# Audio attention of a four-layer kernel: four heads at a time on tiles of TensorE

### Which function is being tuned?

```python
# 16 heads of 16 features, T = 256 queries, 256 keys
a = layer_norm(ctx, gamma, beta)
Q, K, V = x @ Wq.T, a @ Wk.T, a @ Wv.T          # split into heads
scores = einsum('bhtd,bhsd->bhts', Q, K) * 16 ** -0.5
attn = softmax(where(mask, scores, -inf), -1)
out = einsum('bhts,bhsd->bhtd', attn, V)
x = x + tanh(gate) * (out @ Wo.T)
```

### What does the change do?

A group is one batch and four heads, one out of each quadrant of 32 partitions; there are 16 groups. The four score products of a round use row tiles (32 rows each), with full float32 in place of the three split products, and write to four banks; the four value products of a round use column tiles (32 columns each). Each quadrant holds an even and an odd head: keys and values are kept twice, once with the odd and once with the even heads zeroed, written when they are projected, and the projections of values now come before those of keys. The queries carry the scale with its sign reversed, so VectorE takes a row minimum that serves as the bias of the exponential. A product with a block of ones gives the sums, and the value product is divided by them after each pair of groups; GpSimd's scaling is gone. Copies of the turned weights are shared between ScalarE and VectorE. The output projection and the residual add of a batch run inside the loop, which is unrolled. Some buffers of the recurrent layer trade places. The core of it, removed blocks cut:

```diff
+        VM = KV1[:, :, :].rearrange("p k (m d) -> p k m d", m=TILES)
+        VMH = KV1[:, :, :].rearrange("p k (m h q d) -> p k m h q d", m=TILES, q=2, d=D1)
         W1L = sb("W1L", [P, 4, C, E])
         BFC2 = sb("BFC2", [P, E])
...
-            RI1 = sb("RI1", [P, 2, 2], F32, scope)
+            P1 = sb("P1", [P, 2, 4, 2, T], F32, scope)
+            PT1 = sb("PT1", [P, 2, 4, 2, T], F32, scope)
+            XT1 = sb("XT1", [P, C, NTOK], F32, scope)
+            AOT = sb("AOT", [P, C, NTOK], F32, scope)
+            RC1 = sb("RC1", [P, T], F32, scope)
+            NM1 = sb("NM1", [P, 2, 4, 2], F32, scope)
             GT = sb("GT", [P, 1], F32, scope)
-            CARRY = sb("CARRY", [P, 1], F32, scope)
-        P1 = P1R[:, :].rearrange("p (n k t) -> p n k t", n=4, k=2)
...
+        KM = [slot(i).rearrange("p (c t) -> p c t", c=C) for i in (2, 7)]
+        XNC = VM[:, 1, :, :]
...
-
-            return j % 2
...
@@ -536,13 +526,13 @@
                     turn(pe, XNC, c, hf, LOW)
             def audio_keys(q):
-                if q == 0:
+                pe.wait_ge(v1_ready, q + 1)
+                proj(4 + q, W1L[:, 1, :, :].rearrange("p c e -> p (c e)"), 0, AT, q % 2, q // 2).then_inc(k1_proj, 1)
+            def audio_values(pair):
+                if pair == 0:
                     pe.wait_ge(ld_w1l, 16)
...
+                    pe.wait_ge(at_ready, 4)
                 rows(4 + pair, W1L[:, 2, :, :].rearrange("p c e -> p (c e)"), AT, pair).then_inc(v1_proj, 1)
             def bias_products(a, bank):
@@ -613,9 +603,10 @@
                     bias_products(0, 3)
                 if li == 0:
                     context_rows()
+                    pe.wait_ge(g_ready, 4)
+                    for pair in range(4):
+                        audio_values(pair)
                     for q in range(4):
-                        if q == 0:
-                            pe.wait_ge(g_ready, 4)
                         audio_keys(q)
                 for n, k in enumerate((0, 1, 2, 3, 4, 5, "bonus", 6, 7)):
@@ -642,9 +633,7 @@
                         last.then_inc(coef_sum, 1)
                 if li == 0:
                     pe.wait_ge(coef_ready, 1)
...
+                    pe.wait_ge(k1_out, 4)
                 if li == 1:
                     bias_products(1, 7)
@@ -686,79 +675,91 @@
...
@@ -686,79 +675,91 @@
                         pe.wait_ge(fk_sq, 4 * (li + 1))
                         rows(4 + pair, WRK[:, FV:FV + 512], KK2, pair).then_inc(fv_ready, 1)
...
+            def group_scores(n):
+                b, c, par = GROUPS[n]
+                pe.wait_ge(q1_out, (0, 2, 1, 3).index(2 * c + b // 2) + 1)
+                if n:
+                    pe.wait_ge(sc_masked, 8 * n)
                 for tt in range(2):
...
+                    for g in range(4):
+                        rows_ = slice(32 * g, 32 * g + 32)
+                        last = nc.tensor.matmul(banks[g][:, tt * T:(tt + 1) * T],
+                                                Q1[rows_, c, (2 * b + tt) * P:(2 * b + tt + 1) * P],
+                                                KM[par][rows_, c, b * T:(b + 1) * T], start=True, stop=True,
+                                                tile_position=(32 * g, 0))
                 last.then_inc(sc_ready, 1)
...
+            def unit_turn(n, g):
+                pe.wait_ge(p1_ready, 4 * n + g + 1)
+                before = 2 * n + g // 2
+                if before:
+                    pe.wait_ge(pt_dve if g % 2 else pt_act, before)
                 for ss in range(2):
                     for tt in range(2):
-                        last = nc.tensor.transpose(banks[2 + g_par(j)][:, ss * T + tt * P:ss * T + (tt + 1) * P],
-                                                   P1[:, j % 4, tt, ss * P:(ss + 1) * P], IDENT)
+                        last = nc.tensor.transpose(banks[4 + g % 2][:, ss * T + tt * P:ss * T + (tt + 1) * P],
+                                                   P1[:, n % 2, g, tt, ss * P:(ss + 1) * P], IDENT)
                 last.then_inc(p1_turned, 1)
...
+            def group_values(n):
+                b, c, par = GROUPS[n]
+                k, bank = n // 2, banks[6 + n // 2 % 2]
+                pe.wait_ge(pt_act, 2 * n + 2)
+                pe.wait_ge(pt_dve, 2 * n + 2)
+                if par == 0:
+                    if k >= 2:
+                        pe.wait_ge(ao_ready, k - 1)
+                    if c == 1 and b:
+                        pe.wait_ge(x_sum, 8 + b)
                 for ss in range(2):
...
+                    for what in range(2):
+                        for g in range(4):
+                            rows_ = slice(32 * g, 32 * g + 32)
+                            w = ONES[:, par, :, :] if what else VM[:, par, 2 * b + ss, c * P + 32 * g:c * P + 32 * g + 32]
+                            last = nc.tensor.matmul(bank[rows_, what * T:(what + 1) * T], w, PT1[:, n % 2, g, ss, :],
+                                                    start=(par == 0 and ss == 0 and what == 0),
+                                                    stop=(par == 1 and ss == 1), skip_group_check=True,
+                                                    tile_position=(0, 32 * g))
                 last.then_inc(pv_done, 1)
+            def audio_out(b):
+                pe.wait_ge(ao_ready, 2 * b + 2)
+                rows(7, W1L[:, 3, :, :].rearrange("p c e -> p (c e)"),
+                     AOT[:, :, :].rearrange("p c (b t) -> p (c b) t", b=B), b).then_inc(out1_ready, 1)
             def audio():
                 pe.wait_ge(fr_th, 4)
                 for c, hf in TURN_ORDER:
                     pe.wait_ge(x_sum, 6 + 2 * hf)
                     turn(pe, X, c, hf, LOW)
-                pe.wait_ge(xt_ready, 4)
-                for q in range(4):
+                for q in QUARTERS:
+                    if q % 2 == 0:
+                        pe.wait_ge(xt_ready, 2 if q == 0 else 4)
+                    if q == 2:
+                        pe.wait_ge(xt_ready, 4)
                     proj(4 + q, W1L[:, 0, :, :].rearrange("p c e -> p (c e)"), 0,
                          XT1[:, :, :].rearrange("p c (b t) -> p (c b) t", b=B), q % 2, q // 2).then_inc(q1_proj, 1)
...
+                pe.wait_ge(xt_ready, 4)
+                pe.wait_ge(ones_set, 4)
+                N = len(GROUPS)
+                for it in range(N + 3):
+                    if 1 <= it <= N:
+                        if it == 1:
+                            pe.wait_ge(q1_out, 4)
+                        unit_turn(it - 1, 0)
+                    if it < N:
+                        group_scores(it)
+                    if 1 <= it <= N:
+                        unit_turn(it - 1, 1)
+                    if 2 <= it < N + 2:
+                        group_values(it - 2)
+                    if 1 <= it <= N:
+                        unit_turn(it - 1, 2)
+                        unit_turn(it - 1, 3)
+                    if it >= 6 and it % 4 == 2:
+                        audio_out((it - 6) // 4)
...
@@ -949,13 +950,21 @@
                                          bias=VECA[:, B1 + c:B1 + c + 1]).then_inc(at_ready, 1)
             def audio_keys(q):
-                act.wait_ge(k1_proj, q + 1)
-                nc.scalar.copy(K1[:, q // 2, (q % 2) * HALF:(q % 2 + 1) * HALF], banks[4 + q][:, :]).then_inc(k1_out, 1)
+                act.wait_ge(k1_proj, 4)
+                act.wait_ge(parity_ready, 2)
+                for par in range(2):
+                    last = nc.scalar.activation(KM[par][:, q // 2, (q % 2) * HALF:(q % 2 + 1) * HALF], banks[4 + q][:, :],
+                                                ACT.Copy, scale=PARITY[:, par:par + 1])
+                last.then_inc(k1_out, 1)
             def audio_values(pair):
                 act.wait_ge(v1_proj, pair + 1)
-                nc.scalar.copy(V1[:, 2 * pair:2 * pair + 2, :],
-                               banks[4 + pair][:, :].rearrange("p (m d) -> p m d", m=2)).then_inc(v1_ready, 1)
+                act.wait_ge(vm_clear, 2)
+                for par in range(2):
+                    last = nc.scalar.copy(VMH[:, par, 2 * pair:2 * pair + 2, :, par, :],
+                                          banks[4 + pair][:, :].rearrange("p (m h q d) -> p m h q d", m=2, q=2, d=D1)
+                                          [:, :, :, par, :])
+                last.then_inc(v1_ready, 1)
             def shifted_rows(li, n_ln, n_turn, w, b, prev, where):
@@ -1076,43 +1084,33 @@
                     act.wait_ge(turned, 16 + i + 1)
                     nc.scalar.copy(XT1[:, c, hf * HALF:(hf + 1) * HALF], banks[2 * c + hf][:, :]).then_inc(xt_ready, 1)
                 nc.scalar.activation(GT[:, :], VECA[:, GATE:GATE + 1], ACT.Tanh).then_inc(gate_done, 1)
...
+                for i, q in enumerate(QUARTERS):
+                    act.wait_ge(q1_proj, i + 1)
+                    nc.scalar.activation(Q1[:, q // 2, (q % 2) * HALF:(q % 2 + 1) * HALF], banks[4 + q][:, :],
```

(213 more changed lines are left out.)

41 lines of the change are left out of this document (3 added, 38 removed).

### What did one profiled run look like?

The page is one execution under the profiler, slowest core; times in us unless marked ns, Lnnn a source line. Parts: engine busy times, 40 slices in busy tenths (PEclk is TensorE's granted clock), DMA queues, the critical chain, the costliest instruction groups (busy, mean ns, idle before and its releaser), DMA issues.

```text
span 1268.7 us, 21739 instructions
## 1 busy us (share of the span) xinstructions
PE 1158.3 (91%) x6672; PEld 932.7 (74%) x6672; DVE 955.2 (75%) x2230; ACT 672.6 (53%) x1740; POOL 395.5 (31%) x466
## 2 busy tenths in 40 slices
PE   6986598899989965888999999999999999999988
PEld 3433266699974432367999999998799999999868
DVE  6479936788863499576888878888788887888962
ACT  3430043688863200245666666666666666666772
POOL 2410000466734310011444334434144433443600
PEclk9988899999999987999999999999999999999999
DMA  6550010200012920120111001011001100110001
GB/s 214 69 64 0 0 34 1 108 1 1 1 49 48 112 74 0 34 75 9 34 34 29 25 25 31 23 33 35 9 27 35 33 21 24 33 62 9 5 1 34
DMA packets 36698, 46.14 MB, mean 36 GB/s; under 512 B 7458, under 2 KB 29476, under 8 KB 36004
## 3 DMA queue, kind: packets, MB, share of 16 engines
q1 hardware_dynamic: 36644, 45.46, 15.4%
HBM read 33.92 MB, written 1.05 MB: 28 GB/s over the span
## 4 chain that ended last, share of the span: by engine, by line
PE 52%; DVE 7%; issue 2%; ACT 2%; POOL 1%; SPq 0%; DMA 0%; ACTq 0%
PE bank L769 15%; PE bank L770 14%; PE bank L771 14%; PE bank L836 4%; DVE AR L1368 3%; PE bank L518 2%; PE bank L811 1%; DVE AR L1386 1%; DVE XNT L276 0%; PE bank L631 0%; SPq L428 0%; DVE PB L1631 0%; POOL P L1827 0%; DVE X L1607 0%; ACT HF L1231 0%
## 5 line engine op out<-in xcount | busy, mean ns | idle before, releaser
L1827 POOL TENSOR_TENSOR P<-P,RI 128x257 f32<-128x257 f32 x256 | 151.9, 616 | 316.5 <-DVE RI L1625 316.5
L1175 ACT ACTIVATE P<-bank,NM 128x257 f32<-128x257 f32 x256 | 119.4, 473 | 85.4 <-DVE NM L1614 83.9
L631 PE MATMUL bank<-AR,CONST 128*128 128x512 f32 x144 | 83.6, 737 | 54.0 <-DVE AR L1386 54.0
L631 PEld LDWEIGHTS bank<-AR,CONST 128*128 128x128 f32 x144 | 33.0, 239 | 103.0 <-DVE AR L1386 64.9
L1795 POOL TENSOR_TENSOR P1R<-P1R,RI 128x512 f32<-128x512 f32 x64 | 86.3, 1348 | 51.5 <-DVE RI L1517 51.5
L1614 DVE TENSOR_REDUCE NM<-bank 128x1 f32<-128x257 f32 x256 | 97.2, 417 | 5.5 <-PE bank L771 3.3
L507 PE MATMUL bank<-AR,WRK 128*128 128x512 f32 x208 | 97.1, 623 | 3.0 <-ACT AR L1002 2.8
L1619 DVE TENSOR_TENSOR PT3l<-bank,PT3h 128x512 fp32r<-128x512 f32 x128 | 86.1, 672 | 11.2 <-ACT PT3h L1165 11.2
L1165 ACT CAST PT3h<-bank 128x512 fp32r<-128x512 f32 x128 | 76.1, 594 | 33.4 <-PE bank L836 33.3
L1607 DVE TENSOR_TENSOR X<-bank,X 128x512 f32<-128x512 f32 x128 | 86.8, 678 | 1.5 <-PE bank L811 1.5
L1181 ACT CAST C3h<-bank 128x256 fp32r<-128x256 f32 x128 | 48.1, 375 | 74.8 <-PE bank L771 69.0
(11 more groups left out here) (211 smaller groups left out, 3715.2 us busy)
## 6 DMA issues: line engine op xcount, KB each, us to landing
AR<-AR SPq DMA_DIRECT2D x80, 128.0 KB, 6.0
WQK<-in_w SPq DMA_DIRECT2D x32, 256.0 KB, 2.6
KV<-in_w SPq DMA_DIRECT2D x2, 2048.0 KB, 7.8
WV<-in_wv SPq DMA_DIRECT2D x16, 256.0 KB, 2.6
WO<-in_w SPq DMA_DIRECT2D x32, 128.0 KB, 2.0
WRK<-in_wrk SPq DMA_DIRECT2D x1, 3200.0 KB, 12.1
WRK<-in_wrk SPq DMA_DIRECT2D x1, 2304.0 KB, 12.6
X<-in_x SPq DMA_DIRECT2D x2, 512.0 KB, 4.1
```

The source lines that it names most:

```text
L631: last = nc.tensor.matmul(banks[q][:, :], IDENT, src[:, 2 * q:2 * q + 2, :], start=(n == 0), stop=(n == 8), skip_group_check=True)
L1175: nc.scalar.activation(P3[:, s % 2, tt, 0:T + 1], banks[tt][:, 0:T + 1], ACT.Exp, bias=NM3[:, s % 2, tt:tt + 1], accum_out=RS3[:, s % 2, t ...
L1827: nc.gpsimd.tensor_tensor(P3[:, s % 2, tt, 0:T + 1], P3[:, s % 2, tt, 0:T + 1], RI3[:, s % 2, tt:tt + 1].to_broadcast([P, T + 1]), ALU.mul ...
```

### How long did it take before?

| | us |
|---|---|
| time, median of three runs | 1272.45 |
| profiled execution | 1270.5 |
| its span | 1268.7 |
| PE busy in the span | 1158.3 (91%) |
| DVE busy | 955.2 (75%) |
| ACT busy | 672.6 (53%) |
| POOL busy | 395.5 (31%) |
| first masked value tile of the audio stage cleared (POOL) | 222.1 |
| its first and last value product start (PE) | 239.7, 364.1 |

### Faster or slower?

Change in run time: -0.97%.

The changed kernel takes 1259.62 us (median of four runs, 1258.09 to 1262.78), the kernel before beside it 1272.76 us: a ratio of 0.9903, 95% interval 0.9885 to 0.9921. It is 13.1 us faster, against 28.5 forecast; the time lies inside the range.

The account below looks back on a forecast made before the run. TensorE set the pace before; with tiles overlapping, VectorE would, at 6.2 us a group, 99 us for 16. The loop gives 29 us, head and tail 4, making 1239; a 5 us allowance gives 1244 us, range 1222 to 1266.

Parts of the forecast that it names:

- four heads' products on separate tiles: Audio loop, TensorE: if tiles overlap, a group of four heads takes 5.5 us at most, against 8.0 for four units.
- the loop at 6.2 us a group: Audio loop: VectorE sets the pace, 5.1 us of work plus 1.1 of alternation; 99 us for 16 groups, gaining 29.
- The alternation of scores and minima: Audio loop: with single score banks, minima and next scores alternate, adding 1.1 us a group to VectorE's 5.1.
- The division: Audio loop, VectorE: two 256-wide passes every second group, counted as 0.4 us per group.
- allowance of 5 us for a slower reciprocal: Added to 1239 us: 5 us for a wide reciprocal slower than a plain pass and copies added to the layer before.
- the forecast's sum: Whole kernel: loop gain of 29 us plus 4 us from head and tail, making 1239 us before the 5 us allowance.
- A row minimum: Audio loop, VectorE: eight row minima a group at 0.38 us each, 48.9 us for 128.
- Head and tail of the stage: Audio stage ends: key splits leave the head, three of four output products leave the tail; 4 us more gained.

### Why the gain was forecast twice too large

**Why the kernel is faster.** The forecast was that four heads' products on separate tiles run at the same time, and that TensorE then no longer sets the pace. That holds, and it is the main cause of the gain: over fifteen groups TensorE is busy 84.40 of 107.38 us, 5.6 us a group where four units took 8.0, and the forecast had put 5.5. In the changed kernel sixteen full-float32 products for values and sums take 1.86 us, four rounds about 0.45 us apart; a single such product took 0.51 us at most before. With the same products reordered so that neighbours mostly fall on the same column tile, they take 4.5 us, TensorE is busy 114.68 of 121.46 us of the loop at 8.19 us a plain group, and the kernel takes 1274.25 us (a single run) in place of 1259.62: losing most of the overlap of the products for values and sums costs 14.6 us, all that the change had gained (13.1). That the score products overlap is read from the trace alone: eight of them take 1.15 us, in either order, and no run took that overlap away. What one full-float32 score product in place of three split ones gives by itself wasn't tried either. The Trainium skill (TensorEngine Tiling, Key Properties) says that tiles run weight loads and products in parallel; this trace agrees, with 1.86 us for sixteen products. The Trainium skill (TensorEngine Tiling, PSUM Bottleneck) warns that the copies out of PSUM may become the bottleneck next. Here it was not the copies alone: VectorE, which reads the scores out of PSUM, is busy only 75.49 of 107.38 us, and the loop became an alternation of its reads and the next scores.

**Why it is only 13.1 us and not 28.5.** The forecast put the loop at 6.2 us a group once VectorE sets the pace, 29 us less than before; measured are 7.16 on average, over a stretch that leaves out two of the eight divisions. From the first row maximum (or minimum) of the stage to the last, the loop shrank by 13.0 us (125.1 to 112.1). Two terms of the sum were too small.

- The alternation of scores and minima was put at 1.1 us a group. VectorE waited 33.9 us for scores in 16 groups; without the first wait of 2.83 that is 2.07 us for each of the other 15, 14.5 us too much in all. The step that failed: the forecast set this wait at about the score products alone, which it had priced at 1.0 us, and left out what TensorE's order puts ahead of them. That is a turn, and the turn waits for ScalarE's copy of the turn two before it, so copy, turn (0.63 us) and scores (1.15 us) stand behind the last minimum. With the scores alone moved ahead of that turn, the kernel took 1248.05 us, 11.6 less, the plain period fell from 5.95 to 4.99 us, and VectorE's idle time in the loop from 2.13 to 1.22 us a group, close to the 1.1 forecast.
- The division was put at two plain passes of 0.38 us, with part of an allowance of 5 us for a slower reciprocal. This term was too small because no row had priced the operation. The reciprocal of 256 columns takes 1.75 us; with a plain copy of 0.42 us in its place (the division left out) the kernel took 1248.06 us, 11.6 less. The Trainium skill (VectorE: DVE Perf Modes, First, the fixed hardware budget) says that the reciprocal is an iterative divide with a repeat count of eight. The trace agrees that it costs several plain passes, 4.2 times the copy; it does not show the count. Taken against the kernel before of its own runs, each of these two gains is 10.0 us rather than 11.6.

With both costs away (the scores moved, the division left out) the kernel took 1234.43 us, 25.2 less than the change. Against the kernel before of the same runs that is a gain of 36.8 us; the forecast's sum, ahead of its allowance for the reciprocal, was 33. So the rest of the sum was about right, some 4 us too cautious, and these two terms are the shortfall.

**What was right or too high elsewhere.** A row minimum starts every 0.345 us rather than 0.38, worth 0.3 us a group the other way, some 5 us in all; that these 5 us hid part of the shortfall, and helped the time to fall inside the range, is luck. Head and tail of the stage came nearly as forecast (4 us). From ScalarE's first copy of the turned x to the first row maximum or minimum it takes 10.3 us in place of 12.6, and from the last one to the first normalised rows of the next layer 11.7 in place of 12.5: 3.1 us together.

**What lay outside the stage.** At the start of the stage the trace of the changed kernel is 1.2 us behind that of the kernel before (222.34 against 221.11). This is not clear of the spread: in the four other runs, whose code is the same up to there, the stage starts between 220.78 and 224.80 us. The value projections of the changed kernel, which had stood between the scans and the next products of the first recurrent layer, were moved ahead; but TensorE there waits for a transfer, so nearly all of their 7 us had been free. TensorE's timeline of the kernel before, then of the changed one:

```profile
159.72 4.34 PE L631 MATMUL bank<-AR,CONST 128*128 128x512 f32 x6
163.90 7.07 PE L518 MATMUL bank<-W1L,AR 128*128 128x256 f32 x32
171.65 3.70 PE L657 MATMUL bank<-AR,CONST 128*128 128x512 f32 x8 [0.68 <-ACT KV L957]
```

```profile
159.41 3.75 PE L622 MATMUL bank<-AR,CONST 128*128 128x512 f32 x6
169.97 6.22 PE L646 MATMUL bank<-AR,CONST 128*128 128x512 f32 x8 [6.80 <-DMA AR<-AR]
```

In place of the projections (163.90, 7.07 us) stands a wait of 6.80 us for the transfer, and the eight records of products behind it take 6.22 us, not 3.70: the granted clock of 163 to 177 us is 0.76 where it was 1.00, after TensorE had been idle for the wait. So these products start 1.7 us earlier and end 0.8 later. The wait is 6.80 to 6.86 us and the products take 5.96 to 6.62 in the four other runs too.

Behind the stage the profiled execution gives back 4.0 of the 14.9 us that it has gained by the next layer's first wide product (388.35 against 373.42; the spans differ by 10.9). The computation there is the same, and the granted clock (the column ahead of the last two) is lower in the same stretches. Windows of the kernel before and of the changed one:

```profile
440.00:520.00 80.00, 50.42 (x116) 22.40 (x115) 78.28 (x81) 5.96 (x19) 5.40 (x2) 0.82 0.10 31
520.00:600.00 80.00, 70.28 (x294) 48.41 (x293) 49.93 (x114) 37.41 (x68) 6.38 (x5) 0.97 0.17 47
```

```profile
425.10:505.10 80.00, 50.35 (x116) 22.41 (x115) 78.65 (x82) 5.96 (x19) 5.87 (x2) 0.79 0.09 30
505.10:585.00 79.90, 70.44 (x281) 48.18 (x280) 49.19 (x112) 36.05 (x62) 6.60 (x5) 0.93 0.16 43
```

Why the clock is granted less often there wasn't tried; by the medians the whole gain is 13.1 us, so part of the 4.0 is this execution's own: with the sums copied, and the same code behind the stage, 0.4 was given back (26.4 us gained by then, 26.0 in the span).

### What carries over to other kernels?

When a stage turns from one busy engine to an alternation of two over single buffers, its period is a chain: write down, in the queue's order, everything that stands between the last read of a bank and the next write to it, and put the product that the other engine waits for ahead of work that waits for a third. Price a wide reciprocal by itself, since a plain pass of the same width took a quarter of its time here. Work that stands where its engine waits for a transfer can be nearly free: look for that wait before moving it away.

### What did the runs show of the hardware?

- Products that share a column tile and follow each other overlap less than products on different ones: sixteen products for values and sums take 4.5 us head by head and 1.86 us in turn. For row tiles the order made no difference with two products to a tile: 1.17 us head by head, 1.15 in turn. Why the two kinds differ wasn't tried.
- VectorE's reciprocal of 128 x 256 float32 takes 1753 ns, a copy of the same data 419 ns.
- In the loop of the change the granted clock is below 1.00 (0.97 and 0.96 in the two windows shown) although TensorE is busy four fifths of the time: spells at the lower of its two levels. In these spells a group's scores took 2.09 us in place of 1.15 in two of sixteen groups and 1.82 in a third, some 2.5 us in all. It is no main cause of the shortfall.
